# Experts' numbers carried in TensorE registers across the rounds of a loop over expert tiles

### What is the reference?

```python
logits = xf @ w_router                       # 256 -> 32 experts
... # top 4 of 8 groups, then top 6 experts: topk_idx, topk_w
combine = zeros((T, E)).at[arange(T)[:, None], topk_idx].add(topk_w)
g = einsum('th,ehm->etm', xf, gate_w)        # 256 -> 176, each expert
u = einsum('th,ehm->etm', xf, up_w)
eo = einsum('etm,emh->eth', silu(g) * u, down_w)
routed = einsum('te,eth->th', combine, eo)
shared = silu(xf @ sh_gate_w) * (xf @ sh_up_w) @ sh_down_w
return (routed + shared).reshape(b, s, h)
```

### What does the change do?

The numbers of a round's last two tiles and of the next round's first tile are copied into three registers, allocated ahead of the loop. The next round copies them into fresh registers at its start and doesn't read them from the table. The read of a round's first number moves from the head of that round to the last tile of the round before. A round of the loop has 8 reads in place of 10, and three copies at its start and three near its end.

```diff
                 def one_round(r, first=False, last=False):
 
                     known = {}
+                    if not first:
+                        for n, t in enumerate((-2, -1, 0)):
+                            known[t] = pe.snap(carried[n], min_val=0, max_val=E - 1)
                     for s in range(UNROLL + 2 * last):
                         if s >= UNROLL:
                             late_gate_up(0, s - UNROLL)
                         if not last or s < UNROLL - 1:
                             turn_rows(*off(r, s, 1))
                         if s < UNROLL:
-                            if s == 0:
+                            if first and s == 0:
                                 known[s] = expert_of(r, s)
                             gate_up(r, s, known[s])
                         done = off(r, s, -2)
-                        if s < 2 and not first:
-                            known[s - 2] = expert_of(*done)
-                        if s + 1 < UNROLL:
+                        if s + 1 < UNROLL or (s + 1 == UNROLL and not last):
                             known[s + 1] = expert_of(r, s + 1)
+                            if s + 1 >= UNROLL - 2:
+                                pe.reg_mov(carried[s + 3 - UNROLL], known[s + 1])
                         if s <= UNROLL and not (first and s == 0):
                             turn_hidden(*off(r, s, -1))
                         if s - 2 in known:
...
+                carried = [pe.alloc_register(f"carried{n}") for n in range(3)]
                 turn_rows(0, 0)
                 one_round(0, first=True)
                 with pe.Fori(1, ROUNDS - 1) as r:
```

### What did one profiled run look like?

How to read it: one execution, slowest core, us unless ns; L and a number is a source line. 1 busy time by engine, 2 the same in 40 slices (tenths; PEclk the granted TensorE clock), 3 DMA queues, 4 the chain that set the end, 5 groups by cost and what they waited for, 6 DMA issues and landing times.

```text
span 1108.2 us, 24433 instructions
## 1 busy us (share of the span) xinstructions
PE 1043.2 (94%) x6148; PEld 691.9 (62%) x6149; DVE 570.4 (51%) x1860; ACT 395.5 (36%) x1018; POOL 543.3 (49%) x448
## 2 busy tenths in 40 slices
PE   7999999999999699799999999999999999999998
PEld 7777776776776355565556556556556556556645
DVE  3567657667675463244444444444444444444435
ACT  3353544544524211033333333333333333333310
POOL 2000734635537177046656565655555655656610
PEclk9999999999999799999999999999999999999999
DMA  8132735737537289447667767666667666667678
GB/s 243 56 103 60 222 127 162 216 111 194 168 100 235 73 239 256 140 87 114 114 104 114 114 105 114 113 106 111 114 105 115 111 105 112 114 105 115 94 202 288
DMA packets 147457, 151.93 MB, mean 137 GB/s; under 512 B 15360, under 2 KB 139232, under 8 KB 147424
## 3 DMA queue, kind: packets, MB, share of 16 engines
q0 software_dynamic: 41472, 54.65, 31.5%
q1 hardware_dynamic: 98624, 89.95, 28.0%
q10 hardware_dynamic: 7328, 6.90, 2.4%
HBM read 75.44 MB, written 76.01 MB: 137 GB/s over the span
## 4 chain that ended last, share of the span: by engine, by line
PE 55%; issue 2%; DVE 0%; ACT 0%
PE pb L1706 25%; PE pb L1715 9%; PE pb L1720 6%; PE pb L1694 6%; PE pb L1732 4%; PE pb L1750 3%; PE pb L1765 2%; PE pb L1723 0%; DVE wgu L1648 0%; DVE wgu L1666 0%; DVE wgu L1645 0%; DVE ye L1607 0%; ACT xeT L1568 0%
## 5 line engine op out<-in xcount | busy, mean ns | idle before, releaser
L1554 POOL DMA_INDIRECT acc_d<-ye,token x224 | 349.5, 1560 | 268.7 <-DVE ye L1607 170.8
L1706 PE MATMUL pb<-wgu,xeT 128*128 x896 | 306.8, 465 | 2.8 <-issue 2.6
L257 POOL DMA_INDIRECT rows_d<-xp,slots x192 | 186.6, 972 | 223.9 <-issue 153.6
L1706 PEld LDWEIGHTS pb<-wgu,xeT 128*128 128x128 f32 x896 | 153.9, 192 | 53.7 <-issue 5.1
L1618 DVE COPY token<-xp 128x1 uint32<-128x1 uint32 x224 | 34.4, 154 | 292.9 <-ACT sg L1583 292.9
L1568 ACT ACTIVATE xeT<-pb 128x256 f32<-128x256 f32 x224 | 86.0, 384 | 166.8 <-PE pb L1694 166.0
L1583 ACT ACTIVATE sg<-pb 128x177 f32<-128x177 f32 x224 | 71.7, 320 | 188.7 <-PE pb L1706 188.7
L1715 PE MATMUL pb<-wd,hT 128*128 x448 | 138.1, 390 | 0.0
L942 PE MATMUL pg<-xnT,wqk 128*128 128x256 f32 x512 | 118.0, 382 | 0.0
L1623 DVE SCALAR_TENSOR_TENSOR hp<-hg,sg,pb 128x176 f32<-128x176 f32 x336 | 103.1, 335 | 8.0
L942 PEld LDWEIGHTS pg<-xnT,wqk 128*128 128x128 f32 x512 | 95.0, 190 | 16.9 <-issue 5.2
(11 more groups left out here) (207 smaller groups left out, 1167.0 us busy)
## 6 DMA issues: line engine op xcount, KB each, us to landing
xp<-rows_d SPq DMA_DIRECT2D x224, 128.5 KB, 2.5
wgu<-acc_d SPq DMA_DIRECT2D x16, 512.0 KB, 8.1
wgu<-in_L_ffn_gate_w SPq DMA_DIRECT2D x16, 352.0 KB
wgu<-in_L_ffn_up_w SPq DMA_DIRECT2D x16, 352.0 KB
wd<-in_L_ffn_down_w SPq DMA_DIRECT2D x112, 48.0 KB
rows_d<-pad_row SPq DMA_DIRECT2D x8, 514.0 KB, 11.1
xt<-in_L_attn_x SPq DMA_DIRECT2D x16, 256.0 KB, 3.4
xr<-in_L_attn_x SPq DMA_DIRECT2D x16, 256.0 KB, 3.7
```

What stands on the lines that cost most here:

```text
L257: pool.indirect_dma_start(R["rows_d"][:, :], bass.IndirectOffsetOnAxis(ap=R["slots"][:, p, b * ST + t, k:k + 1], axis=0), R["xp"][p][b][:, ...
L1554: pool.indirect_dma_start(acc_d[s % 2][:, :], bass.IndirectOffsetOnAxis(ap=token[s][:], axis=0), ye[z][:], None, compute_op=ALU.add).then_ ...
L1706: ins = nc.tensor.matmul(pb[:, 2 + p, 0:WIDE], xeT[p][:, k, :], wgu[:, bass.ds(e, 1), k, :].rearrange("p o c -> p (o c)"), start=(k == 0), ...
```

### What were the times without the change?

| | before |
|---|---|
| median of 3 runs | 1112.04 us (1107.74 to 1113.71) |
| profiled execution | 1109.98 us, span 1108.2 us |
| TensorE matmuls busy | 1043.2 us, 94% |
| TensorE weight loads busy | 691.9 us, 62% |
| VectorE busy | 570.4 us, 51% |
| GpSimd busy | 543.3 us, 49% |
| ScalarE busy | 395.5 us, 36% |
| mean granted TensorE clock | 0.988 |
| first to last gate matmul of the expert tiles | 469.7 to 1046.7 us |

### Faster or slower?

Faster: a run takes 3.5% less time than it did.

The changed kernel took 1072.56 us (median of 4 runs, 1072.08 to 1073.43), the kernel before 1112.57 us beside it: ratio 0.9649, 95% interval 0.962 to 0.9679, which is 40.0 us less. The profiled executions are 1109.98 us before and 1072.08 us after.

A forecast was written before the change was run, and what follows sets the result against it. TensorE, 94% busy, was taken to set the pace over most of the profile's second half. Round starts cost 27 x 1.37 = 37 us extra; about 0.8 of it, 30 us, gives 1112 - 30 = 1082 us, range 1071 to 1100.

The forecast's parts named there:

- Two tiles at a round's start lose 0.71 + 0.66 us, and second reads are the reason.: Before the hidden transposes of tiles 0 and 1, which read two experts' numbers: 1.37 us a round over the steady pace.
- Only 18.1 us of the loss shows as idle time; the rest is overlap lost beside each gap.: Expert loop: 41.8 us over the steady pace, 18.1 us of it visible idle, the rest lost pipeline overlap.
- The read moved to the end of the round before hides there.: End of the round before: one read a tile hides behind the gate matmuls; no size of its own.
- The copies are short beside a read.: Three register copies in and three out each round, taken to be short beside a read; no size given.
- About 0.8 of the 37 us can be gained, as the jump stays in front of the first gap.: Round starts: the loop's jump stays before the first gap, so about 0.8 of 37 us is gained, 30 us.
- No row prices a single read.: Expert-number reads in the loop: the profile rows give no cost for one, a reason for taking only 0.8.
- a third of a gap, the case for which 12 us of gain were named: Round starts: if a read is only a third of the gap, the gain is about 12 us; no chance given.
- The copies could cost as much as the reads, for 1118 us.: TensorE's sequencer: copies and address arithmetic cost as much as reads, 0.2 us more a round, 1118 us; slower 0.04.

The follow-up runs named there:

- the two halves: Two kernels, each with part of the change: only the old two carried, 1080.52 us; only the next round's first carried, 1089.46 us.

### Why was the prediction right, and where it was too small?

1082 us were forecast, with a range of 1071 to 1100, and 1072.56 us were measured, close to its lower end. The change removes 36.8 us from the expert loop (first to last gate matmul 577.0 us before, 540.2 us after), and the main cause is that TensorE's sequencer, which takes the program's instructions in their order, no longer falls behind the matmuls at a round's start. A read of an expert's number holds the sequencer for 0.75 us, and no matmul was queued meanwhile: before the change, two reads filled it from 613.8 to 615.3 us, the matmuls queued ahead of them were over at 615.10, and the next began at 615.54. One read a tile hides behind the matmuls already in the queue; a second read in tiles 0 and 1, the read at the head and the loop's jump together did not. The sequencer's rows in the trace give the account. The table has the mean over 25 starts of a round, from the first instruction of the loop's end to the one that lets the named matmuls be issued; beside it, when they are due at the steady pace, read from one round of the changed kernel's timeline, where the jump begins at 623.0 us and the matmuls start at 624.75, 625.94 and 628.00 us. Besides the kernel before and the change, the table has a kernel that carries only a round's last two numbers and still reads the first at the head ("only the old two carried"), and one that carries only the next round's first and still has the second reads in tiles 0 and 1.

| | tile 0's gate matmuls | tile 0's hidden transposes | tile 1's hidden transposes | first to last gate matmul |
|---|---|---|---|---|
| due at the steady pace | 1.75 us | 2.9 us | 5.0 us | |
| kernel before | 1.80 | 3.80 | 6.33 | 577.0 us |
| all three carried (the change) | 1.27 | 2.48 | 4.22 | 540.2 us |
| only the old two carried | 2.08 | 3.28 | 4.96 | 549.0 us |
| only the next round's first carried | 1.03 | 3.00 | 5.50 | 558.7 us |

What is earlier than the first row costs nothing; for what is later, TensorE waits. Before, tile 0's transposes were 3.80 - 2.9 = 0.9 us late and tile 1's 0.4 us more, about the 1.36 us that a round has lost (36.8 / 27). After, all three are in time in the mean, with 0.4 to 0.8 us to spare. With only the old two carried, tile 0's gate matmuls are 0.33 us late, and the loop lost 0.33 us a round against the change. With only the next round's first carried, tile 1's transposes are 0.5 us late, and the loop lost 0.69 us a round; the table leaves 0.2 us of that open.

Not all of this time is work. It holds a wait of the sequencer at each head for the next tile's rows, whose stops end 0.03 us after the transfer lands: 0.18 us before, 0.33 us after, 0.35 and 0.20 us with the two halves (the mean stop less the shortest). Before the change it is the small part; with the read left at the head it is about as long as the 0.33 us that were lost, as the read stands behind the wait and leaves no lead.

- *Two tiles at a round's start lose 0.71 + 0.66 us, and second reads are the reason.* Right in the main. With the second reads gone and the head's read left in place, the waits before the transposes vanished, and 0.33 us of the 1.36 us a round stayed, now ahead of tile 0's gate matmuls. And with as many reads as before, but the second ones at tiles 4 and 6, the kernel took 1073.03 us (ratio 0.9696) and the loop 542.2 us: the place of the reads counts, not their number.
- *Only 18.1 us of the loss shows as idle time; the rest is overlap lost beside each gap.* Right: the idle time by "issue" before the transposes, 18.1 us, went, and TensorE's busy time fell by 18.2 us, from 1043.2 to 1025.0 us, for the same passes. At one gap before, the transposes came 0.60 us after their steady place (615.54 - 613.75 in place of 1.19 us), of which 0.44 us show as idle.
- *The read moved to the end of the round before hides there.* Right: tile 7, the last of a round, had no read, and TensorE shows no wait there afterwards.
- *The copies are short beside a read.* Right: the copies in show as one register instruction of 183 ns behind the jump where 59 ns stood, the three copies out as one of 29 ns each.
- *About 0.8 of the 37 us can be gained, as the jump stays in front of the first gap.* This is the step that failed, as a size: 30 us were forecast, and 36.8 us came in the loop, nearly the whole of the 37 us. The jump stays and still takes the sequencer's time, but it no longer ends in an idle TensorE, as what follows it leaves time to catch up. The share was guessed as if each delay had a part of its own in the gap. The sequencer's delays did not divide that way here: only what exceeds the due time counted. With the last two tiles' numbers alone carried the loop gained 28.0 us, with the next round's first alone 18.3 us, 46.3 in all against 36.8 together.
- *No row prices a single read.* Wrong: the view of the read's own line shows its loads (0.30 us) and their register work, and with them the sum could have been made. At 0.75 us each, tile 0's and tile 1's second reads and the head's read take about 2.2 us from a sequencer that was 1.3 us late. Nor is a read a third of a gap, the case for which 12 us of gain were named: 0.75 us is more than either gap (0.71 and 0.66).
- *The copies could cost as much as the reads, for 1118 us.* It did not come about. What more work in the sequencer costs was seen with a second read in every tile: 1122.1 us, 0.23 us lost for each added read of 0.75 us.

The measured 40.0 us are somewhat more than the 37.9 us between the two profiled spans: the median before was 1112.57 us, 2.6 us above the execution that was profiled. The ratio 0.9649 on the 1108.17 us that the same kernel took beside the experiments is 38.9 us.

The time at a loop's head varies mostly with the wait for the next tile's rows. With the old two alone carried it stopped the sequencer for 0.06 to 1.13 us, while the load behind it took 306 to 316 ns in 21 of 25 starts and 377 to 654 ns in four. What stays open is why some loads are longer, and the 0.2 us a round named above.

### What carries over to other kernels?

When a saturated engine shows idle time that ends by "issue", ask the trace for its register, branch and load instructions by their line, and add them up to the late instruction, with the sequencer's own waits in between. Compare that with when the instruction is due at the steady pace: only the excess is there to be gained. Spread such reads so that no stretch holds more than the queue hides, put a value's read a tile ahead of its use, and move reads away from a loop's jump. Removing half of a pile of such work can gain more than half of the whole, so the halves' gains are not to be added.

### What was not expected?

- TensorE's compare-and-branch at the loop's end takes 208 ns in the median. The Trainium skill, in "Advanced Engine Details and Errata", section "Control Flow Timing", has about 108 ns for one; the rows of line 1797 in the kernel before differ from it, and the measurement decides:

```profile
L1797 PEldq COMPARE_BRANCH  x26: 76/208/238, 507.9 to 1027.3; - x26
```

- With TensorE out of the way a new wait comes near. The page's group of the copy that empties the down matmuls, after; before, its 18.0 us of idle time were put down to TensorE:

```profile
L1607 DVE COPY ye<-pb 128x256 f32<-128x256 f32 x224 | 89.0, 419 | 72.3 <-DMA acc_d<-ye,token 66.3
```

VectorE now waits 66.3 us for the scatter-add DMAs to free its buffers. In the loop TensorE does not feel it yet: its waits name no such copy. But the chain that ended last now runs over these DMAs between 992.9 and 1030 us (3% of the span, where the chain before shows none). From the last gate matmul to the end of the span it is 60.3 us, 61.5 before, so nothing was lost there.
